# Four-bit weights on eight cores: gathers in groups of four row groups, sums as appended columns, permuted columns, a new front, and GpSimd forming eleven of the tiles

## Chip, cores, metric

The kernel runs on all 8 cores of one Trainium2 chip. Each core computes one of the eight batch rows from start to end and nothing passes between cores. The metric is the device time in microseconds of the slowest core.

## The reference

A gated cross-attention layer followed by a gated feed-forward layer whose weights are stored as four-bit integers. Per core x and ctx are 128 x 512.

```python
def dequant(qweight, scales, qzeros, g_idx):     # 8 four-bit values per int32
    return (w4 - z4[g_idx]) * scales[g_idx]      # z4 is the stored zero plus 1

def attention(key, value, query):
    sim = softmax(einsum('ncs,nds->ncd', key, query) * 128 ** -0.5, axis=1)
    return einsum('ncd,nds->ncs', sim, value)

def ffn(x):
    Wg, Wu, Wd = dequant(gate...), dequant(up...), dequant(down...)   # 512x1376, 512x1376, 1376x512
    return (silu(x @ Wg) * (x @ Wu)) @ Wd

x = x + tanh(g_xattn) * attention(ctx, ctx, layernorm(x))
x = x + tanh(g_ffn) * ffn(layernorm(x))
```

Gate and up have 4 groups of scales and zeros over their rows, down has 10; `g_idx` gives the group of each row and is read at run time.

## The kernel before, in words

The program is written engine by engine: each of TensorE, VectorE, ScalarE, GpSimd and SyncE has a list of instructions written out by hand, and semaphores tie the lists together. An engine works through its list in order.

The 1376 inner columns are cut into three chunks (352, 512 and 512 columns). A tile of weights is 128 rows of one chunk: 24 tiles for gate and up (the list `jobs`: chunk, gate or up, row tile) and 11 for down. To form a tile, TensorE multiplies a one-hot matrix of the rows' groups by a table of scales, which puts each row's scale into PSUM: this is `gather(n)`, a matmul with 32 rows. As bf16 cannot hold an fp32 scale, the table holds each scale as three bf16 parts in 32 rows. VectorE then takes the four-bit values (unpacked in place by `unpack`) minus 8, times the gathered scale: `weight(n)`. Gathers go around a ring of three PSUM banks. The last 6 down tiles go another way: `gather_last` puts their scales into two banks, ScalarE copies them out and centres the words, and GpSimd multiplies.

`project(j)` multiplies the tokens by tile j; an fp32 matmul is two instructions in the trace. The list `GATHERS_AFTER` says how many gathers have been issued after each projection. The zeros of the quantisation are taken into account at the end of each chunk: `sum_tokens` adds up the tokens of each group (`hot_sum`), the sums are split into bf16 parts (`sum_split`), and `zeros_part` multiplies them by a table of zeros times scales, turned by `turn_zero_table`. Down does the same with `sum_down` and `zeros_part_down`.

`form_hidden` writes the gated product of a chunk, with its columns permuted into the order in which the four-bit values are packed, `turn_hidden` transposes it and ScalarE copies it. `project_down` multiplies it by the down tiles in two halves of 256 columns, and `y` is stored by halves.

Ahead of the projections stands the front: both inputs are loaded, VectorE takes the statistics and centres ctx, TensorE transposes both, the scores, the softmax and `x2T` (the tokens after attention, transposed, not yet scaled by the second layernorm) follow. In the same time VectorE makes group indices, one-hots and split scale tables from `consts`, `ints` and `scales`, which are three loads.

Of the kernel before, what the change touches and what calls it, by code (L numbers as in the profile page):

```python
# [12 lines left out]
CORES = 8  # L29
# [15 lines left out]

QUARTER = P // 4
REST = SHORT // PACK - QUARTER
DOWN_TILES = [3, KT, KT]
# [4 lines left out]
LAST = 6  # L53

# [11 lines left out]
LONG_COLS = BLOCKS * GROUPS * GI  # L71
SHORT_COLS = 2 * SHORT_BLOCKS * GI
GU_COLS = LONG_COLS + SHORT_COLS
DOWN_COLS = BLOCKS * GD
Z_COLS = GU_COLS + DOWN_COLS
S_COLS = GU_COLS + GROUPS * DOWN_COLS


C_ROW_GU, C_ROW_D = 0, ROWS
N_IDX = 2 * KT + PICKS  # L80
C_GROUPS = 2 * ROWS
# [3 lines left out]
C_LEFT_D = C_LEFT_GU + 2  # L85
C_COLS = C_LEFT_D + 2
I_IDX, I_SHIFT, I_SHIFT_FOUR, I_SHIFT_ALL, I_NIBBLES, I_ZSHIFT, I_NIBBLE, I_ZQ = 0, *range(N_IDX, N_IDX + 7)
I_COLS = I_ZQ + Z_COLS
DOWN_SUM_ROWS = COMBOS * GD
WARM_UP, WARM_BETWEEN = 18, 4  # L90


GATHERS_BEFORE = 3
GATHERS_AFTER = [5, 6, 8, 9, 11, 13, 14, 16, 17, 18, 19, 21, 22, 23, 24, 25, 26, 27, 28, 29] + [29] * 4
# [11 lines left out]

def build_program():
# [5 lines left out]
    x_order_in = dram("x_order_in", [P, D], F32)  # L113
    ctx_order_in = dram("ctx_order_in", [P, D], F32)
    consts_in = dram("consts_in", [P, C_COLS], F32)
    scales_in = dram("scales_in", [P, S_COLS], F32)
    ints_in = dram("ints_in", [P, I_COLS], I32)
# [4 lines left out]
    with ExitStack() as stack:  # L122
# [3 lines left out]
        def sem(name):  # L126
            return stack.enter_context(nc.semaphore(name))

        x_order, ctx_order = sb("x_order", [P, D], F32), sb("ctx_order", [P, D], F32)
        x_c = sb("x_c", [P, D], F32)  # L130
        consts, ints = sb("consts", [P, C_COLS], F32), sb("ints", [P, I_COLS], I32)
        scale_parts = sb("scale_parts", [P, PARTS, S_COLS], F32)
        zero_parts = sb("zero_parts", [P, PARTS, Z_COLS], F32)
        z4 = sb("z4", [P, Z_COLS], I32)
        z_float = sb("z_float", [P, Z_COLS], F32)
        to_turn = sb("to_turn", [P, 3, BLOCKS, P], BF16)
        zeros_to_turn = sb("zeros_to_turn", [P, 2, BLOCKS, P], BF16)
        table = sb("table", [P, 3, D], BF16)
        zero_table = sb("zero_table", [P, 2, D], BF16)
        last_scales = sb("last_scales", [P, LAST, D], F32)  # L140
        words = [sb(f"words{c}", [P, 2, WIDTH[c]], I32) for c in range(3)]
        down_words = sb("down_words", [P, 4, D], I32)
        w_gu = [sb(f"w_gu{c}", [P, 2, KT, WIDTH[c]], F32) for c in range(3)]
        last_words = sb("last_words", [P, LAST, D], BF16)
        w_down = sb("w_down", [P, DT, D], F32)
        ident = sb("ident", [P, P], F32)
        ident_b = sb("ident_b", [P, P], BF16)
        index = sb("index", [P, 3, N_IDX], F32)
        hot_gu = sb("hot_gu", [P, KT, 2, ROWS], BF16)
        hot_down = sb("hot_down", [P, PICKS, ROWS], BF16)  # L150
        pick_gu = sb("pick_gu", [P, KT, P], BF16)
        pick_down = sb("pick_down", [P, 3, P], BF16)
        ctx_c = sb("ctx_c", [P, D], F32)
        ctxT, xT, x2T = (sb(n, [P, KT, P], F32) for n in ("ctxT", "xT", "x2T"))
        probs = sb("probs", [P, P], F32)
# [5 lines left out]
        table_probe = sb("table_probe", [P, 1], F32)  # L161
        sum_left = sb("sum_left", [P, 3, P], F32)
        down_sum_left = sb("down_sum_left", [DOWN_SUM_ROWS, 3, P], F32)
        hot_sum = sb("hot_sum", [P, KT, P], F32)
        hot_down_sum = sb("hot_down_sum", [P, DT, DOWN_SUM_ROWS], F32)
# [4 lines left out]
        hiddenT = sb("hiddenT", [P, DT, P], F32)  # L170
        y = sb("y", [P, D], F32)

        half_pow, veps1, rstd1, score_scale, neg_max, exp_bias, exp_sum, exp_inv, veps2, rstd2, tanh_scale, h_scale, neg_mean = (
            small[:, n:n + 1] for n in range(13))
# [3 lines left out]
        xT_ps, ctxT_ps, score_ps, x2_ps = psum[:, 0], psum[:, 1], psum[:, 2, 0:P], psum[:, 3]  # L178
        x2T_ps = [psum[:, half, 0:2 * P] for half in range(2)]
        pick_gu_ps = psum[:, 7].bitcast(BF16)[:, 0:KT * P]  # L180
        table_ps = [psum[:, bank].bitcast(BF16)[:, 0:D] for bank in (5, 6, 4)]
        pick_down_ps = psum[:, 4].bitcast(BF16)[:, D:D + 3 * P]
        zero_table_ps = psum[:, 4].bitcast(BF16).rearrange("p (s n) -> p s n", s=2)
        down_ps = [psum[:, bank, 0:HALF] for bank in (1, 2)]
        sums_ps = psum[:, 3, 0:P]

        turn_ps = [psum[:, 5], psum[:, 6], psum[:, 5]]
        down_sums_ps = psum[0:DOWN_SUM_ROWS, 7, 0:P]
        RING = 3

        def acc_bank(c, gu):
            return (2 * c + gu) % 5

        def last_scale_ps(i):
            return psum[:, (2, 4)[i % 2]]

        def gather_bank(n):
            return psum[:, 5 + (n + 1) % RING]


        jobs = [(c, gu, t) for c in range(3) for gu in range(2) for t in range(KT)]
        GU_JOBS = len(jobs)
        RING_JOBS = GU_JOBS + DT - LAST
        scales = scale_parts[:, 0, :]

        def table_place(c, gu):

            base = (ROWS * gu) if c == 1 else (2 * ROWS + ROWS * gu)
            return slice(base, base + ROWS), (1 if c == 0 else 0)

        (first_table, x_order_loaded, ctx_order_loaded, consts_loaded, scales_loaded, ints_loaded, down_loaded, stored,
         warm_made) = (sem(n) for n in (
             "first_table", "x_order_loaded", "ctx_order_loaded", "consts_loaded", "scales_loaded", "ints_loaded",
             "down_loaded", "stored", "warm_made"))
        words_loaded = [sem(f"words{c}_loaded") for c in range(3)]
        (ident_made, ident_b_made, index_step, hot_made, hot_down_made, hot_sum_made, hot_down_sum_made, half_pow_made) = (sem(n) for n in (
            "ident_made", "ident_b_made", "index_step", "hot_made", "hot_down_made", "hot_sum_made", "hot_down_sum_made", "half_pow_made"))
        (hot_turned, pick_copied, pick_down_copied, turn_cleared, parts_made, scales_placed, down_scales_placed) = (
            sem(n) for n in ("hot_turned", "pick_copied", "pick_down_copied", "turn_cleared", "parts_made",
                             "scales_placed", "down_scales_placed"))  # L220
        table_turned, table_copied = [sem(f"table{n}_turned") for n in range(3)], [sem(f"table{n}_copied") for n in range(3)]
        (z_unpacked, zero_step, zeros_placed, zeros_turned, zeros_copied, last_gathered, last_scales_copied, last_words_centred,
         last_formed) = (sem(n) for n in (
             "z_unpacked", "zero_step", "zeros_placed", "zeros_turned", "zeros_copied", "last_gathered", "last_scales_copied",
             "last_words_centred", "last_formed"))
# [15 lines left out]
        def _(sp):  # L241
# [5 lines left out]
            for c in range(3):  # L247
                sp.dma_start(words[c][:, :, :], words_in[c]).then_inc(words_loaded[c], 16)
# [87 lines left out]
        def _(dve):  # L336
# [36 lines left out]
            def scale_part(n):  # L373

                if n == 1:
                    dve.wait_ge(scales_loaded, 16)
                else:
                    dve.wait_ge(parts_made, n - 1)
# [540 lines left out]
```

## Time and profile before

| | |
|---|---|
| median of 2 runs | 68.96 us (67.56 and 70.37) |
| profiled execution | 67.17 us, its span 65.6 us |
| spans of the 8 cores | 64.0 to 65.6 us |
| granted TensorE clock, mean of each core | 0.994 to 1.000 |
| busy: TensorE, VectorE, GpSimd, ScalarE | 59.5, 38.2, 19.2, 18.0 us |
| loads | 3.24 MB read, all in the first 16 us |

Busy time is time in which an engine had an instruction under way on the slowest core. The chain of work is followed back from the last instruction, at each step to what released it or to the instruction before it on its engine; its pieces add up to the span.

### The profile page before, as it was taken

How to read it: one execution, taken by the hardware profiler on the slowest of the kernel's cores; microseconds unless marked ns; L12 is line 12 of the kernel's file. 1: busy time of each engine (PE TensorE's matmuls, PEld its weight loads, DVE VectorE, ACT ScalarE, POOL GpSimd, SP SyncE). 2: the span in 40 equal slices, each digit the busy share in tenths (PEclk: the TensorE clock that was granted, in tenths of full speed). 3: DMA queues.
4: the chain of work that ended last, by engine and by line, in shares of the span. 5: the costliest groups of instructions: out<-in, count | busy, mean ns of one | idle time of the engine just before them, and what ended most of it. 6: DMA issues, size and time to landing. Idle time of an engine off the chain costs nothing.

```text
span 65.6 us, 1005 instructions; the slowest of 8 cores (64.0 to 65.6 us)
## 1 busy us (share of the span) xinstructions
PE 59.5 (91%) x263; PEld 31.8 (49%) x263; DVE 38.2 (58%) x76; ACT 18.0 (27%) x33; POOL 19.2 (29%) x46
## 2 busy tenths in 40 slices
PE   0999767899989999999999999999999999999930
PEld 0678456673423642423232222325368788786600
DVE  1047198859898399988588998558404600023220
ACT  2600563870425142230798000000224000300000
POOL 3960059767942000000299990000000000000000
PEclk9999999999999999999999999999999999999998
DMA  0598899960000000000000000000000000000022
GB/s 0 126 258 116 253 312 340 317 250 10 10 5 0 0 0 0 0 0 0 0 5 0 0 0 0 0 10 0 0 0 0 0 0 0 0 0 0 0 80 80
DMA packets 1589, 3.56 MB, mean 54 GB/s; under 512 B 304, under 2 KB 816, under 8 KB 1456
## 3 DMA queue, kind: packets, MB, share of 16 engines
q1 hardware_dynamic: 1440, 3.38, 18.4%
q10 hardware_dynamic: 144, 0.13, 0.6%
q8 instruction: 2, 0.03, 0.2%
q14 instruction: 3, 0.02, 0.1%
HBM read 3.24 MB, written 0.26 MB: 53 GB/s over the span
## 4 chain that ended last, share of the span: by engine, by line
PE 76%; DMA 8%; DVE 4%; issue 3%; SPq 2%; ACT 1%; DVEq 0%; ACTq 0%
PE psum L668 34%; PE psum L719 16%; PE psum L642 9%; DMA ints<-ints_in 8%; PE psum L708 4%; PE psum L637 2%; PE psum L700 2%; PE psum L789 2%; PE psum L793 2%; PE psum L675 1%; DVE hot_down L369 1%; PE psum L655 1%; PE psum L735 1%; PE psum L684 1%; ACT table L560 1%
## 5 line engine op out<-in xcount | busy, mean ns | idle before, releaser
L668 PE MATMUL psum<-w_gu,x2T 128*128 128x512 f32 (+1 forms) x48 | 24.1, 590 | 0.0
L418 DVE SCALAR_TENSOR_TENSOR w_gu<-words,psum 128x512 f32<-128x512 uint8 (+1 forms) x24 | 14.3, 628 | 2.9 <-PE psum L642 2.4
L719 PE MATMUL psum<-w_down,hiddenT 128*128 128x256 f32 x44 | 11.0, 391 | 0.0
L333 POOL TENSOR_TENSOR w_down<-last_words,last_scales 128x512 f32<-128x512 bf16 x6 | 7.0, 1205 | 12.1 <-ACT last_words L571 12.1
L668 PEld LDWEIGHTS psum<-w_gu,x2T 128*128 128x128 f32 x48 | 7.4, 188 | 6.3 <-issue 6.3
L719 PEld LDWEIGHTS psum<-w_down,hiddenT 128*128 128x128 f32 x44 | 7.9, 189 | 1.6 <-issue 0.5
L642 PE MATMUL psum<-table,pick_gu 32*128 32x512 bf16 (+1 forms) x24 | 7.1, 359 | 0.5 <-ACT table L560 0.2
L584 ACT ACTIVATE hiddenT<-psum 128x512 f32<-128x512 f32 (+1 forms) x3 | 1.7, 561 | 18.3 <-PE psum L700 18.3
L642 PEld LDWEIGHTS psum<-table,pick_gu 32*128 32x128 bf16 x24 | 1.7, 91 | 9.9 <-issue 9.6
L690 PE MATMUL psum<-warm 128*128 128x256 bf16 x22 | 5.0, 418 | 1.6 <-DVE warm L474 1.6
L564 ACT ACTIVATE last_scales<-psum 128x512 f32<-128x512 f32 x6 | 3.6, 597 | 6.6 <-PE psum L655 6.6
L690 PEld LDWEIGHTS psum<-warm 128*128 128x128 bf16 x22 | 3.2, 147 | 2.8 <-issue 1.6
L418 DVE SCALAR_TENSOR_TENSOR w_down<-down_words,psum 128x512 f32<-128x512 uint8 x5 | 3.4, 687 | 1.6 <-PE psum L637 1.5
L571 ACT ACTIVATE last_words<-down_words 128x512 bf16<-128x512 uint8 x6 | 3.3, 619 | 3.1 <-DVE down_words L397 3.1
L466 DVE COPY down_sum_left<-psum 60x128 f32<-60x128 f32 x1 | 0.3, 283 | 6.3 <-PE psum L708 6.3
L429 DVE SCALAR_TENSOR_TENSOR gated<-tanh_g,psum 128x512 f32<-128x512 f32 (+1 forms) x3 | 1.9, 628 | 3.4 <-ACT tanh_g L579 3.4
L708 PE MATMUL psum<-hiddenT,hot_down_sum 128*60 128x128 f32 x22 | 3.0, 279 | 0.0
L708 PEld LDWEIGHTS psum<-hiddenT,hot_down_sum 128*60 128x60 f32 x22 | 2.3, 132 | 0.8 <-issue 0.8
L447 DVE SCALAR_TENSOR_TENSOR hidden<-gated,small,psum 128x512 f32<-128x512 f32 x2 | 2.3, 1144 | 0.6 <-DVE gated L429 0.6
L397 DVE TENSOR_SCALAR down_words<-down_words,ints 128x512 int32<-128x512 int32 (+1 forms) x3 | 2.6, 910 | 0.0
L549 DVE SCALAR_TENSOR_TENSOR y<-psum,tanhs,x 128x256 f32<-128x256 f32 x2 | 1.0, 484 | 2.8 <-PE psum L719 2.8
L397 DVE TENSOR_SCALAR words<-words,ints 128x1024 int32<-128x1024 int32 (+1 forms) x3 | 2.5, 822 | 0.0
(102 smaller groups left out, 64.5 us busy)
## 6 DMA issues: line engine op xcount, KB each, us to landing
words<-words_in SPq DMA_DIRECT2D x2, 512.0 KB, 8.0
down_words<-down_in SPq DMA_DIRECT2D x1, 1024.0 KB, 10.6
words<-words_in SPq DMA_DIRECT2D x1, 352.0 KB, 5.8
ctx_order<-ctx_order_in SPq DMA_DIRECT2D x1, 256.0 KB, 3.1
x_order<-x_order_in SPq DMA_DIRECT2D x1, 256.0 KB, 3.3
out<-y SPq DMA_DIRECT2D x1, 128.0 KB, 1.7
out<-y ACTq DMA_DIRECT2D x1, 128.0 KB, 1.8
scale_parts<-scales_in SPq DMA_DIRECT2D x1, 124.0 KB, 5.2
```

The source lines that it names most:

```text
L333: pool.tensor_tensor(w_down[:, DT - LAST + i, :], last_words[:, i, :], last_scales[:, i, :], ALU.mult).then_inc(last_formed, 1)
L397: dve.tensor_scalar(tile, tile, ints[:, shift:shift + 1], ints[:, I_NIBBLES:I_NIBBLES + 1], ALU.logical_shift_right, ALU.bitwise_and).then ...
L418: dve.scalar_tensor_tensor(out=tile, in0=source.bitcast(U8).rearrange("p (n t) -> p n t", t=4)[:, :, t], scalar=-CENTRE, in1=scale, op0=AL ...
L429: dve.scalar_tensor_tensor(out=gated[:, c % 2, 0:WIDTH[c]], in0=tanh_g[:, c % 2, 0:WIDTH[c]], scalar=1.0, in1=psum[:, acc_bank(c, 0), 0:WI ...
L447: dve.scalar_tensor_tensor(out=hidden[:, FIRST_DOWN[c]:FIRST_DOWN[c] + KT, :].rearrange("p t (h r) -> p t h r", h=2), in0=gate.rearrange(o ...
L564: act.activation(last_scales[:, i, :], last_scale_ps(i), ACT.Copy).then_inc(last_scales_copied, 1)
L571: act.activation(last_words[:, i, :], down_words[:, slot, :].bitcast(U8).rearrange("p (n t) -> p n t", t=4)[:, :, byte], ACT.Copy, bias=-C ...
L642: pe.matmul(gather_bank(n)[:, 0:WIDTH[c]], pick_gu[rows, t, :], table[rows, slot, 0:WIDTH[c]], start=True, stop=True, tile_position=(rows. ...
L668: pe.matmul(psum[:, acc_bank(c, gu), 0:WIDTH[c]], x2T[:, t, :], w_gu[c][:, gu, t, :], start=(t == 0), stop=False)
L690: pe.matmul(psum[:, 4, 0:2 * P], warm[:, 0:P], warm[:, :], start=True, stop=True)
L708: mm = pe.matmul(down_sums_ps, hot_down_sum[:, i, :], hiddenT[:, i, :], start=(i == 0), stop=(i == DT - 1))
L719: mm = pe.matmul(down_ps[half], hiddenT[:, i, :], w_down[:, i, half * HALF:(half + 1) * HALF], start=(i == 0), stop=(i == DT - 1))
```

## The change

- Gathers. A tile's gather uses row group n mod 4 and PSUM bank 4 + n mod 4. `gather_group(g)` issues the four gathers of tiles 4g to 4g+3 one after the other, and waits first until all tiles of the groups before are formed (VectorE) or copied (ScalarE). There are nine groups, the last with three tiles; the lists `GATHERS_BEFORE`, `GATHERS_AFTER` and the ring go. To make this possible each scale table is repeated in four row groups (`four_times`), so that there are seven tables of 128 rows where there were three.
- Tiles. GpSimd forms tiles 3, 7, 11, 15, 19, 23, 27, 30, 31, 33 and 34 (`POOL_TILES`), from scales that ScalarE copied and words that it centred; VectorE forms the other 24.
- Sums. The one-hots of the gate and up groups are appended to the first four gate tiles as 8 more columns, so that the token sums come out of `project`; VectorE widens them, TensorE turns them once and they are split as before. The down one-hots are appended to the down tiles as 10 columns; the down sums are put into spare columns of the third hidden tile, turned again, and meet the zeros, which are in spare rows of that tile's weights. `sum_tokens`, `sum_down`, `zeros_part_down` go.
- Columns. The host permutes the columns of words, scales and zeros, so that the hidden part is written in order.
- Front. Both inputs are transposed as loaded; the means enter the scores as one more matmul (`mean_diag`, `ctx_means`); GpSimd centres ctx; scales, constants and indices are one load, zeros and their shifts another; the down one-hots are made later. The minimum of the negated scores comes with the scaling.
- End. The second half of `y` is written and stored in two pieces.

The core of the diff:

```diff
+POOL_TILES = [3, 7, 11, 15, 19, 23, 27, 30, 31, 33, 34]
+DVE_TILES = [n for n in range(TILES) if n not in POOL_TILES]
...
-        def gather_bank(n):
-            return psum[:, 5 + (n + 1) % RING]
+        def gather_bank(n):
+            return psum[:, 4 + n % GROUPS]
...
+            def gather(n):
+                rows = slice(ROWS * (n % GROUPS), ROWS * (n % GROUPS) + ROWS)
+                if n >= GU_JOBS:
+                    i = n - GU_JOBS
+                    pe.matmul(gather_bank(n), pick_down[rows, i // GROUPS, :], table[rows, 6, :], start=True, stop=True,
+                              tile_position=(rows.start, 0)).then_inc(gathered, 1)
+                    return
+                c, gu, t = JOBS[n]
+                pe.matmul(gather_bank(n)[:, 0:WIDTH[c]], pick_gu[rows, gu, :], table[rows, 2 * c + gu, 0:WIDTH[c]],
+                          start=True, stop=True, tile_position=(rows.start, 0)).then_inc(gathered, 1)
+
+            def gather_group(group):
+                if group:
+                    pe.wait_ge(w_formed, sum(n < GROUPS * group for n in DVE_TILES))
+                    pe.wait_ge(pool_scales_copied, sum(n < GROUPS * group for n in POOL_TILES))
+                pe.wait_ge(table_copied, min(group, 6) + 1)
+                for n in range(GROUPS * group, min(GROUPS * (group + 1), TILES)):
+                    gather(n)
...
             def project(j):
-                pe.wait_ge(w_formed, j + 1)
-                pe.matmul(psum[:, acc_bank(c, gu), 0:WIDTH[c]], x2T[:, t, :], w_gu[c][:, gu, t, :], start=(t == 0), stop=False)
+                wait_formed(j)
+                width = WIDTH[c] + (SUMS if (c, gu) == (0, 0) else 0)
+                mm = pe.matmul(psum[:, acc_bank[c][gu], 0:width], x2T[:, t, :], w_gu[c][gu][:, t, 0:width], start=(t == 0), stop=(t == KT - 1),
+                               skip_group_check=True)
+                return mm
...
+            project(0)
+            project(1)
+            gather_group(1)
+            pe.wait_ge(x2_made, 1)
+            turn_tables((4, 5))
+            project(2)
+            pe.wait_ge(down_scales_placed, 3)
+            turn_tables((6,))
+            project(3).then_inc(summed, 1)
+            project(4)
+            project(5)
+            gather_group(2)
+            pe.wait_ge(sums_copied, 2)
+            pe.wait_ge(table_copied, 7)
+            pe.transpose(turned_sums_ps, sums_wide[:, :, :, :, :].rearrange("p c m r g -> p (c m r g)"), ident[:, :]).then_inc(sums_turned, 1)
+            project(6)
...
+            pe.wait_ge(pick_down_copied, 1)
+            project(16)
+            project(17)
...
+            turn_hidden(1)
+            gather_group(7)
...
+            def form(k):
+                n = POOL_TILES[k]
+                pool.wait_ge(pool_scales_copied, k + 1)
+                pool.wait_ge(pool_words_centred, k + 1)
+                if n < GU_JOBS:
+                    c, gu, t = JOBS[n]
+                    pool.tensor_tensor(w_gu[c][gu][:, t, 0:WIDTH[c]], pool_words[:, k, 0:WIDTH[c]], pool_scales[:, k, 0:WIDTH[c]],
+                                       ALU.mult).then_inc(pool_formed, 1)
+                    return
...
+            for n in (16, 17, 18):
+                weight(n)
+            unpack(flat(down_words[:, 2:4, :]), down_loaded)
+            gate(1)
+            for n in (20, 21, 22):
+                weight(n)
+            form_hidden(1)
+            unpack(down_words[:, 0, :], down_loaded, C_SHIFT_FOUR)
+            unpack(down_words[:, 1, :], down_loaded, C_SHIFT_ALL)
+            for n in (24, 25, 26, 28, 29):
+                weight(n)
```

On TensorE, groups 3, 4 and 7 are followed by a pair of `zeros_part`, and `gather_group(8)` stands behind `project(23)`. On GpSimd, `form(0)` stands behind the first step of the zeros, `form(1)` behind the nine copies into the zero table, `form(3)` behind the second layernorm's scale.

## Rows read from the trace of the kernel before

**Rows 1.** Busy time of the engines, from the page.

```profile
PE 59.5 (91%) x263; PEld 31.8 (49%) x263; DVE 38.2 (58%) x76; ACT 18.0 (27%) x33; POOL 19.2 (29%) x46
```

**Rows 2.** Stretches: length, busy PE, PEld, DVE, ACT, POOL, granted clock, DMA share, GB/s.

```profile
15.60:27.20 11.60, 11.35 (x52) 4.82 (x51) 9.97 (x20) 3.58 (x6) 3.49 (x18) 1.00 0.01 3
27.20:48.10 20.90, 20.90 (x59) 6.48 (x56) 15.88 (x24) 5.76 (x10) 7.01 (x6) 1.00 0.01 1
48.10:63.00 14.90, 14.82 (x77) 11.23 (x76) 3.29 (x6) 1.77 (x3) 0.00 (x0) 1.00 0.02 5
```

**Rows 3.** The chain that ended last, by line, as shares of the span.

```profile
PE psum L668 34%; PE psum L719 16%; PE psum L642 9%; DMA ints<-ints_in 8%; PE psum L708 4%; PE psum L637 2%; PE psum L700 2%; PE psum L789 2%; PE psum L793 2%; PE psum L675 1%; DVE hot_down L369 1%; PE psum L655 1%; PE psum L735 1%; PE psum L684 1%; ACT table L560 1%
```

**Rows 4.** Pieces of that chain in order of time: start, length, what.

```profile
21.75 0.89 PE psum L675 x8
...
26.29 0.53 PE psum L642 x2
26.83 0.55 PE psum L735 x8
...
28.61 1.05 PE psum L668 x2
29.66 0.32 PE psum L642
...
45.79 0.33 PE psum L700 x3
46.12 1.72 PE psum L668 x4
...
48.74 0.80 PE psum L708 x6
...
53.34 1.92 PE psum L719 x8
...
57.43 1.01 PE psum L708 x8
...
60.37 0.21 PE psum L727
```

**Rows 5.** TensorE in order of time: start, length, instructions, idle before.

```profile
32.49 0.39 PE L642 MATMUL psum<-table,pick_gu 32*128 32x512 bf16 x2
32.50 0.39 PE L684 MATMUL psum<-zero_table,sum_left 32*128 32x512 bf16 x1
32.81 1.12 PE L668 MATMUL psum<-w_gu,x2T 128*128 128x512 f32 x2
```

**Rows 6.** From the same chain: the load that the index work waits for.

```profile
2.44 5.42 DMA ints<-ints_in
```

**Rows 7.** The front, engines in order of time.

```profile
8.56 1.13 PE L764 MATMUL psum<-ctxT,xT 128*128 128x128 f32 x8 [0.84 <-ACT ctxT L590]
...
10.06 0.94 DVE L369 TENSOR_TENSOR hot_down<-index,consts 128x384 bf16<-128x384 f32 x1
10.93 0.28 DVE L496 TENSOR_REDUCE small<-psum 128x1 f32<-128x128 f32 x1
...
15.59 0.76 PE L668 MATMUL psum<-w_gu,x2T 128*128 128x352 f32 x2
```

**Rows 8.** ScalarE's copies and centred words: busy us, mean ns; idle before.

```profile
L564 ACT ACTIVATE last_scales<-psum 128x512 f32<-128x512 f32 x6 | 3.6, 597 | 6.6 <-PE psum L655 6.6
L571 ACT ACTIVATE last_words<-down_words 128x512 bf16<-128x512 uint8 x6 | 3.3, 619 | 3.1 <-DVE down_words L397 3.1
```

**Rows 9.** VectorE in order of time, two pairs of weight tiles.

```profile
26.91 1.28 DVE L418 SCALAR_TENSOR_TENSOR w_gu<-words,psum 128x512 f32<-128x512 uint8 x2
...
36.69 1.27 DVE L418 SCALAR_TENSOR_TENSOR w_gu<-words,psum 128x512 f32<-128x512 uint8 x2
```

**Rows 10.** GpSimd's tiles, two unpackings: ns least, median, most; first and last start.

```profile
L333 POOL TENSOR_TENSOR w_down<-last_words,last_scales x6: 1162/1166/1401, 32.4 to 38.0; 128x512 f32<-128x512 bf16 x6
...
L397 DVE TENSOR_SCALAR down_words<-down_words,ints x2: 539/962/1384, 37.9 to 38.3; 128x512 int32<-128x512 int32 x2
```

**Rows 11.** GpSimd in order of time, its last three tiles.

```profile
35.80 3.65 POOL L333 TENSOR_TENSOR w_down<-last_words,last_scales 128x512 f32<-128x512 bf16 x3
```

More of the change, by code:

```diff
@@ new lines, in down_rows, with split, down_weight @@
+        def down_rows(part):
+            return to_turn[:, GU_UNITS:UNITS, :, part * GD:(part + 1) * GD]
+        def split(tile):
+            return tile.rearrange("p (s n) -> p s n", s=2)
+        def down_weight(i, rows=P):
+            return w_down[0:rows, i, :].rearrange("p (s n) -> p s n", s=2)[:, :, 0:HALF]
+        (first_table, x_loaded, ctx_loaded, tables_loaded, zeros_loaded, down_loaded, stored, warm_made) = (sem(n) for n in (
+            "first_table", "x_loaded", "ctx_loaded", "tables_loaded", "zeros_loaded", "down_loaded", "stored", "warm_made"))
@@ L856, in scale_columns @@
[L856 to L867 removed]
+            pe.wait_ge(sum_hot_made, 1)
@@ new lines, in _ @@
+            project(6)
+            pe.wait_ge(zeros_placed, 3 * len(COMBO_RUNS))
+            for slot in range(2):
+                for b in range(SHORT_BLOCKS if slot else BLOCKS):
+                    mm = pe.transpose(zero_table_ps[:, slot, b * P:(b + 1) * P], zeros_to_turn[:, slot, b, :], ident_b[:, :])
+            mm.then_inc(zeros_turned, 1)
+            project(7)
+            pe.wait_ge(sums_split, 1)
+            project(8)
+            project(9)
+            pe.wait_ge(sums_split, 3)
@@ new lines, in _ @@
+            pe.wait_ge(zeros_copied, 1)
+            gather_group(3)
+            for gu in range(2):
+                zeros_part(0, gu).then_inc(projected, 1)
+            project(10)
+            project(11)
+            project(12)
+            gather_group(4)
+            for gu in range(2):
+                mm = zeros_part(1, gu)
+                if gu == 0:
+                    mm.then_inc(projected, 1)
+            project(13)
+            turn_hidden(0)
+            pe.wait_ge(hot_down_made, 1)
@@ new lines, in _ @@
+            project(21)
+            project(22)
+            project(23).then_inc(projected, 1)
+            gather_group(8)
+            pe.wait_ge(down_hot_made, 1)
+            pe.wait_ge(hiddenT_copied, 2)
+            for i in (0, 1):
+                wait_formed(GU_JOBS + i)
+                for half in range(2):
+                    down_half(i, half)
+            pe.matmul(down_ps[0][:, HOT:SECOND], hiddenT[:, 2, :], w_down[:, 2, HOT:SECOND], start=False, stop=False, skip_group_check=True)
@@ new lines, in _ @@
+            for i in (3, 4):
+                wait_formed(GU_JOBS + i)
+                for half in range(2):
+                    down_half(i, half)
+            turn_hidden(2)
+            for i in (5, 6):
+                wait_formed(GU_JOBS + i)
+                for half in range(2):
+                    down_half(i, half)
+            pe.wait_ge(hiddenT_copied, 3)
+            for i in range(7, DT):
+                wait_formed(GU_JOBS + i)
+                mm = down_half(i, 0)
+            mm.then_inc(down_summed, 1)
```

920 lines of the change are left out of this document (436 added, 484 removed).

## The prediction

> **What bounds the kernel now.** I read the busy shares first, then the chain that ended last, then that chain in order of time, then the other engines in the same stretches. TensorE is busy 59.5 of 65.6 us [rows 1], and from the first projection at 15.6 us to the last product at 63 us it hardly stops: 11.35 of 11.60, 20.90 of 20.90 and 14.82 of 14.90 us [rows 2]. The chain is one of TensorE lines: projections 34%, down products 16%, gathers 9%, sums 4% [rows 3]. So a microsecond taken from TensorE behind 15.6 us is a microsecond of time until another engine is late, and VectorE is next: 9.97 and 15.88 us busy in the two stretches up to 48.1 us, 25.9 of 32.5 [rows 2].
>
> What TensorE pays for is to be seen in the chain's pieces [rows 4]. Two projections of 512 columns with nothing between them take 1.72 us, 0.86 each. With a gather behind it a projection has 1.05 and the gather 0.32: one visit to a 32-row gather costs 1.05 + 0.32 - 0.86 = 0.51 us, of which only 0.32 is the gather; the rest is lost in going over to the 32-row form. A second gather in the same visit adds 0.21 (0.53 for two). And what stands in other row groups runs beside it: at 32.49 us two gathers and a product with the zero table begin, and the next projection begins at 32.81, as after one [rows 5].
>
> The profiled execution took 67.17 us, 1.57 more than its span. The two timed runs, 67.56 and 70.37, have 68.96 as median; I sum against the profiled one and the faster run, which lie 0.6% apart. About 2% is what a measurement of this kernel can tell from no change.
>
> **The gathers.** Before, twenty projections have a visit behind them. Stretch 15.6 to 48.1 us: 32.5 in all; 8 projections of 352 columns (0.86 x 352/512 = 0.59) and 16 of 512 columns make 18.5; token sums 0.89, turning the zero table 0.55, turning the first hidden part 0.33 [rows 4]. That leaves 12.2 us for the visits. After, tiles come in groups of four, each in a row group and a bank of its own; group 0 lies ahead of the first projection, so eight visits remain, 8 x 0.51 = 4.1. The trace shows three products together, never four: a fourth costs between nothing and 0.21 a visit, 0 to 1.7 in all; I take nothing, as three cost nothing. The three pairs of zero products stand behind a group whose four row groups are in use: 0.21 each, 0.6.
>
> **What else is put between the projections.** Twelve table turnings (eight zero turnings took 0.55, so 0.8), seven zero turnings (0.5), one turning of sums (0.1), two hidden turnings (0.33 and 0.44 by the same piece, three and four tiles), three of the down picks (0.2), four of the down zeros (0.44): 2.8 us. New sum: 18.5 + 4.1 + 0.6 + 2.8 = 26.0 against 32.5, a gain of 6.5 us if TensorE never waits. The token sums become eight columns on four projections, about 0.05 us by width.
>
> **The down phase.** It has 14.8 us from 48.1 to 62.9. The three pieces of sums (the first 0.80, the last 1.01, three in all) are 2.8, the two zero products 0.4 [rows 4]; both go. In come ten columns on the first halves (a half of 256 columns is 1.92/8 = 0.24 an instruction, so 0.01 each, 0.2 in all), one product of ten columns (0 to 0.5, taken as 0.2 since its two weight loads remain), one turning of the last tile with a copy on each side. That copy chain has two down tiles of second halves for each hand-over, 0.96 us of cover; without it about 1 us is bare. One hidden turning (0.44) has moved ahead. So 14.8 - 2.8 - 0.4 - 0.4 + 0.2 + 0.2 = 11.6, a gain of 3.2 us. The store in three pieces (SyncE waits for the last) moves the end by -0.3 to +0.3; I take 0.
>
> **The front.** Now the scores are ready at 9.7 us, and VectorE comes to them at 10.93, behind the index work that waited for the integers until 7.86 us [rows 6, 7]; the first projection is at 15.59. After, context and x are turned as they arrive, the means enter as one more product, scales, constants and indices come in one load in third place, the down one-hots leave the front, and the probabilities no longer stand behind 0.94 us of one-hots [rows 7]. What the trace cannot show is when that load lands. If like the integers, at 7.9, I count scale rest, two index steps, last parts, index step and one-hots (about 2 us on VectorE), the exponential behind a table copy, four table copies of 0.6 on ScalarE [rows 8] ahead of the x copies, and come to a first projection at 14.2, 1.4 us earlier. If at 6 us, at 12.4, 3.2 us earlier. The new load stands in front of the place of the integers, so I take 13.1, 2.5 us earlier. The outer bounds are 0 (GpSimd, with a longer clearing, two scale copies and the context's centring ahead of TensorE's turnings, eats it) and 3.2.
>
> TensorE alone: 65.6 - 6.5 - 3.2 - 2.5 = 53.4 us of span, 55.0 of time. That is a floor.
>
> **Who is late then.** VectorE's 25.9 us [rows 2] lose five weight tiles (29 become 24; 0.60 each by two in 1.28 us [rows 9]), 3.0, and gain the last gate and hidden part, which move in ahead of the down phase (1.4), widened sums and another zero step (1.0): about 25, against TensorE's 26.0. ScalarE makes eleven centred tiles and eleven scale copies, 22 instructions of 0.55 to 0.60 [rows 8] where it had twelve. The engines are level, and there is one set of four banks: group g+1 may only be gathered when three tiles of group g are formed and one is copied, and VectorE sits still until then. TensorE keeps the order of its queue, so the next projections stand behind a gather that waits. Walking the four queues in program order by these durations, TensorE waits at three places: project(3) for GpSimd's first tile, which stands behind the zero unpacking (0.4), project(16) for the down picks that ScalarE copies late (0.5), and the gather of group 7, because VectorE's unpackings and the second hidden part stand ahead of its tiles (0.7). That is 1.6 us: 55.0 of span.
>
> **The rule that speaks against it.** GpSimd's six multiplications took 1162 to 1401 ns, and of the two same unpackings that VectorE began at 37.89 us one took 539 and the other 1384 ns, while GpSimd was at work from 35.80 to 39.45 [rows 10, 11]. So an unpacking beside a GpSimd tile can cost 0.85 us more. Weight tiles keep their pace: two took 1.28 us before GpSimd began, and two 1.27 beside it, at 36.69 us [rows 9]. After, GpSimd forms eleven tiles, from early on, and four unpackings and the down one-hots lie in that time: 0 to 5 x 0.85 = 4.3 us on an engine without slack; below 0 is excluded, as no row shows an unpacking that is faster beside GpSimd. In the walk, 0.6 for each of the five makes the wait at group 7 3.6 us instead of 0.7, and the whole 58 us of span. I take the middle, somewhat above it for semaphore hops that the walk leaves out: 3.9 us of waits in all, 57.3 us of span, **58.9 us**.
>
> The Trainium skill, "SBUF — State Buffer", section "Who interferes with whom", says that the port pair shared by the two engines is an exclusive lock held for a whole instruction, that a copy or tensor_scalar in a two-port mode needs it, and that an instruction with at most one SBUF input outside those modes does not. The trace agrees in the one unpacking that waited and in the weights that did not. By that rule the wait is half a tile on the mean and a whole one at most; the last is the second price of rival (c).
>
> **The rivals.** (a) The forecast: waits of 2.5 to 5.5 us, 57.5 to 60.5; chance 0.45. (b) A clean hand-over: unpackings mostly miss GpSimd's tiles and the tables land early; 53.4 + 1.6 - 0.5 of span, 56.1 of time, 55.3 to 57.5; for it speaks that of the two unpackings beside GpSimd one lost nothing; chance 0.2. (c) The lockstep binds: the groups wait in turn for VectorE, ScalarE's copies and GpSimd's early tiles (its first two have the zero work between them, some nine small copies), 0.25 us at each of eight groups on top of the full 4.3: 53.4 + 1.6 + 4.3 + 2 of span, 62.9; or each of the five instructions waits for a whole tile, 1.17 us [rows 10], 58 + 5 x 0.57 of span, 62.4; 60.5 to 63.5; chance 0.2. (d) The four gathers do not run together, so that the change does not do what it says: 3 x 0.21 in eight visits and more in the front, 5 us: 64; the three that began together speak against it [rows 5]; chance 0.07. (e) About the old time, front late and (c) and (d) partly: chance 0.05. (f) Slower: TensorE's clock. The granted clock is 1.00 in all stretches from 15.6 us [rows 2], its upper level, 2.4 GHz, and in those stretches TensorE never pauses for long. After it does, at groups 6 to 8 by up to 3.6 us. Should the clock fall to its lower level there, what is left (down phase and the last projections, 14 us of products) doubles its time; from about 8 us of products at the lower level the gain is gone, and with all 14 the time is 73 us. Against it: the waits are split by projections; chance 0.03.
>
> **How the numbers follow.** The likeliest is (a), 58.9. Cutting the range at 55.5 and 63.0 leaves out (d), (e), (f) and the ends of (b) and (c), 0.2 in all. Faster by over 2%: (a) to (d), 0.92; within 2%: (e), 0.05; slower: (f), 0.03.
>
> **What would show it.** Right: four gather products beginning within 0.05 us of one another and the next projection some 0.32 behind them, nine such places; the first projection at 12.4 to 14.2 us; a down phase of about 11.6 us with no sums products in it; VectorE over 85% busy from there to the last hidden part; single unpackings of over 1 us beside GpSimd tiles; TensorE's longest wait at group 7, for VectorE. Wrong: gathers one after the other by 0.21; a first projection at 15.6 or later, which takes 2.5 us back; waits of TensorE over 6 us in sum, for GpSimd or ScalarE rather than VectorE, which makes (c) true; a granted clock under 1.00 in the last third. The step that I trust least is the sum of waits, as three queues were walked.

## The result, and the profile after

After: 57.98 us (median of 11 runs, 57.62 to 59.82); before, on the same chips: 67.64 us (10 runs). The ratio is 0.861, 95% interval [0.856, 0.866]. Slow executions, such as the one of 59.82 us in which one core's clock is on record with 0.971, are left out of the ratios here and below. The profiled execution took 58.19 us, its span 56.7. The change is 8.9 us of span, and here is where it came from, each stretch of the slowest core beside the forecast:

| stretch | before, us | after, us | change | forecast |
|---|---|---|---|---|
| to the first projection | 15.59 | 14.27 | -1.3 | -2.5 |
| first projection to the first down product | 32.5 | 28.66 | -3.8 | -2.6 (-6.5 and 3.9 of waits) |
| down products | 14.84 | 10.71 | -4.1 | -3.2 |
| last product to the end | 2.67 | 3.06 | +0.4 | 0 |

The two stretches in the middle repeat to 0.1 us over the eight cores of either kernel; the first and the last do not. The first projection begins between 13.95 and 15.59 us before and between 13.35 and 14.35 after; the end takes 2.7 to 2.8 us before and 2.7 to 3.1 after.

The page of after, busy time and the chain by engine, to be held against [rows 1, 3]: TensorE has lost 11.3 us of work, GpSimd gained 4.9 and ScalarE 6.9, and VectorE now has 20% of the chain, where it had 4% (the last line, from the page of before).

```profile
PE 48.2 (85%) x249; PEld 28.9 (51%) x249; DVE 33.7 (60%) x69; ACT 24.9 (44%) x51; POOL 24.1 (43%) x51
...
PE 38%; DVE 20%; issue 16%; DMA 9%; POOL 9%; SPq 1%; DVEq 1%; POOLq 0%
...
PE 76%; DMA 8%; DVE 4%; issue 3%; SPq 2%; ACT 1%; DVEq 0%; ACTq 0%
```

Stretches of after, columns as [rows 2]: front, projections up to the third group, the others, down products, end.

```profile
8.40:14.27 5.87, 4.22 (x39) 3.16 (x39) 3.99 (x13) 3.44 (x11) 3.07 (x8) 1.00 0.95 294
14.27:24.64 10.37, 9.77 (x54) 4.90 (x54) 7.92 (x18) 5.35 (x10) 6.40 (x17) 1.00 0.03 9
24.64:42.93 18.29, 16.87 (x68) 6.80 (x66) 15.80 (x24) 10.25 (x19) 8.39 (x11) 1.00 0.01 1
42.93:53.23 10.30, 10.30 (x53) 8.91 (x51) 1.52 (x3) 2.48 (x5) 2.28 (x2) 1.00 0.00 0
53.23:56.70 3.47, 0.41 (x2) 0.01 (x1) 1.03 (x3) 0.00 (x0) 0.00 (x0) 0.95 0.25 76
```

In the second and third TensorE is busy 26.64 of 28.66 us and waits 2.02. In the third VectorE is nearly level with it, busy for 15.80 of 18.29 us against 16.87. The waits themselves, TensorE's rows (total, times, longest):

```profile
PE psum L651 <- POOL to_turn L293: 1.3, 1, 1.3
PE psum L658 <- DVE w_down L413: 0.7, 1, 0.7
PE psum L662 <- DVE w L405: 0.5, 1, 0.5
PE psum L685 <- POOL w L266: 0.4, 2, 0.3
```

TensorE in order of time: the turning of the first table, four groups, and projections behind one of them. It answers to [rows 5].

```profile
9.71 0.33 PE L651 MATMUL psum<-ident_b,to_turn 128*128 128x128 bf16 x3 [1.34 <-POOL to_turn L293]
...
27.42 0.40 PE L662 MATMUL psum<-table,pick_gu 32*128 32x512 bf16 x4
27.65 0.38 PE L693 MATMUL psum<-zero_table,sum_left 32*128 32x512 bf16 x2
...
32.23 0.40 PE L662 MATMUL psum<-table,pick_gu 32*128 32x512 bf16 x4 [0.49 <-DVE w L405]
...
35.85 0.40 PE L658 MATMUL psum<-table,pick_down 32*128 32x512 bf16 x4
36.17 1.98 PE L685 MATMUL psum<-w,x2T 128*128 128x512 f32 x4
39.29 0.40 PE L658 MATMUL psum<-table,pick_down 32*128 32x512 bf16 x4 [0.69 <-DVE w_down L413]
```

Four gathers begin together and take 0.40 us, as long as one, and the next projections follow 0.32 behind them (35.85 to 36.17). Group 7, at 39.29, has the longest wait behind the front, for VectorE.

The chain of after in the front and in the down phase, answering to [rows 4, 6] (start, length, what):

```profile
1.98 5.07 DMA table_words<-tables_in
...
9.02 0.55 POOL to_turn L293
...
9.71 0.33 PE psum L651 x3
...
10.31 0.95 PE psum L745 x8
11.26 0.26 PE psum L662 x4
11.52 0.55 PE psum L651 x8
12.07 0.99 PE psum L754 x8
13.06 0.88 PE psum L759 x2
...
43.00 1.96 PE psum L706 x8
...
47.38 4.42 PE psum L706 x20
```

### The profile page after: what moved, and what is told of

It reads as the page before. It is cut to its first block, busy times and chain, and to the rows that moved or that the text cites. A ratio compares the mean times of both kernels' runs of the same rounds, so it can differ in the third digit from the quotient of the medians.

```text
span 56.7 us, 1008 instructions; the slowest of 8 cores (55.4 to 56.7 us)
## 1 busy us (share of the span) xinstructions
PE 48.2 (85%) x249; PEld 28.9 (51%) x249; DVE 33.7 (60%) x69; ACT 24.9 (44%) x51; POOL 24.1 (43%) x51
## 4 chain that ended last, share of the span: by engine, by line
PE 38%; DVE 20%; issue 16%; DMA 9%; POOL 9%; SPq 1%; DVEq 1%; POOLq 0%
PE psum L706 17%; PE psum L685 9%; DMA table_words<-tables_in 9%; DVE w L405 7%; DVE w_down L413 2%; PE psum L662 2%; DVE gated L425 2%; PE psum L651 2%; PE psum L754 2%; PE psum L745 2%; POOL w L266 2%; PE psum L759 2%; POOL zeros_to_turn L320 1%; DVE words L392 1%; DVE down_words L392 1%
## 5 line engine op out<-in xcount | busy, mean ns | idle before, releaser
L685 PE MATMUL psum<-w,x2T 128*128 128x512 f32 (+2 forms) x48 | 21.3, 566 | 0.8 <-POOL w L266 0.4
L685 PEld LDWEIGHTS psum<-w,x2T 128*128 128x128 f32 x48 | 8.2, 191 | 8.3 <-issue 7.4
L405 DVE SCALAR_TENSOR_TENSOR w<-words,psum 128x512 f32<-128x512 uint8 (+1 forms) x18 | 10.4, 625 | 1.8 <-PE psum L662 1.6
L706 PE MATMUL psum<-w_down,hiddenT 128*128 128x266 f32 (+1 forms) x40 | 9.6, 388 | 0.0
L549 ACT ACTIVATE pool_scales<-psum 128x512 f32<-128x512 f32 (+1 forms) x11 | 6.3, 572 | 4.6 <-PE psum L662 3.5
L269 POOL TENSOR_TENSOR w_down<-pool_words,pool_scales 128x512 f32<-128x512 bf16 x5 | 5.7, 1164 | 5.7 <-ACT pool_scales L549 5.7
L266 POOL TENSOR_TENSOR w<-pool_words,pool_scales 128x512 f32<-128x512 bf16 (+1 forms) x6 | 6.4, 1063 | 4.2 <-ACT pool_scales L549 4.2
L561 ACT ACTIVATE pool_words<-words 128x512 bf16<-128x512 uint8 (+1 forms) x6 | 3.6, 597 | 4.5 <-DVE words L392 4.5
L413 DVE SCALAR_TENSOR_TENSOR w_down<-down_words,psum 128x512 f32<-128x512 uint8 (+1 forms) x6 | 3.9, 685 | 1.2 <-PE psum L658 1.1
L662 PE MATMUL psum<-table,pick_gu 32*128 32x512 bf16 (+1 forms) x24 | 2.2, 361 | 0.7 <-DVE w L405 0.5
```

The source lines that it names most:

```text
L266: pool.tensor_tensor(w_gu[c][gu][:, t, 0:WIDTH[c]], pool_words[:, k, 0:WIDTH[c]], pool_scales[:, k, 0:WIDTH[c]], ALU.mult).then_inc(pool_f ...
L269: pool.tensor_tensor(down_weight(n - GU_JOBS), split(pool_words[:, k, :]), split(pool_scales[:, k, :]), ALU.mult).then_inc(pool_formed, 1)
L405: dve.scalar_tensor_tensor(out=w_gu[c][gu][:, t, 0:WIDTH[c]], in0=byte(words[c][:, gu, :], t), scalar=-CENTRE, in1=gather_bank(n)[:, 0:WID ...
L413: dve.scalar_tensor_tensor(out=down_weight(i, rows), in0=split(byte(down_words[0:rows, slot, :], t)), scalar=-CENTRE, in1=split(gather_ban ...
L549: act.activation(pool_scales[:, k, 0:width], gather_bank(n)[:, 0:width], ACT.Copy).then_inc(pool_scales_copied, 1)
L561: act.activation(pool_words[:, k, 0:width], source, ACT.Copy, bias=-CENTRE).then_inc(pool_words_centred, 1)
```

## The experiments

Most ratios below rest on three or four executions, the last three on six. Where a difference in time is small, the stretch from the first projection to the down phase is given too; it takes 28.60 to 28.66 us on the eight cores of the changed kernel.

**What the visits are worth.** Theory of the forecast: what counts is how often TensorE goes over to the 32-row form, and that four stand beside one another. In the first kernel groups 1 to 7 are gathered in two visits of two, in the second all four from one row group (each tile takes the scales of the first tile of its group).

```diff
-            gather_group(1)
+            gather_group(1, 0)      # two tiles
             ...project(2)
+            gather_group(1, 1)      # the other two
```

> The changed kernel with each of groups 1 to 7 gathered in two visits of two tiles, the second behind the next projection. Theory (the visit is what the grouping saves): a visit costs TensorE 0.4 to 0.5 us, so seven more cost 2.9 to 3.6 us of its time; it idled 2.0 us between first and last projection, part of which takes some up: 1.5 to 3 us slower than the changed kernel (57.98), so 59.5 to 61. Rival (the hand-over between engines sets the pace, not TensorE's visits): under 0.7 us, as the first two banks are handed over no later and the waits hide the rest.

```diff
-                rows = slice(ROWS * (n % GROUPS), ROWS * (n % GROUPS) + ROWS)
+                rows = slice(0, ROWS)
```

> The changed kernel with all gathers from the first row group: the four of a group still go to four banks in one visit but can't run beside one another, and every tile takes the scales of its group's first tile. Theory (running together is a part of the gain of its own): three more in a line of 0.15 (352 columns) or 0.21 us each in nine groups, 5.2 us of TensorE, of which idle time takes up to 2: 3 to 5 us slower, 61 to 63. Rival (the saved visits are the gain and one tile is all that the others wait for): under 1.5 us.

Two visits: 58.55 us, ratio to before 0.872 [0.866, 0.878], against 0.861 for the change. The rival is right: seven more visits cost 0.6 us of time by the medians, with intervals that touch, and 0.25 us of the stretch from first projection to down phase, which takes 28.9 us on every core. Its row shows why:

```profile
14.79:43.69 28.90, 28.87 (x119) 11.78 (x120) 22.19 (x41) 14.97 (x29) 13.90 (x28) 1.00 0.01 2
```

TensorE is busy 28.87 us there, 2.2 more than after the change (0.32 a visit, where 0.4 to 0.5 was expected), but it hardly waits: the 2.0 us of waits paid for the visits. One row group: 59.88 us, 0.895 [0.886, 0.903]. Its gathers stand in line, 1.03 us for four instead of 0.40:

```profile
19.99 1.03 PE L662 MATMUL psum<-table,pick_gu 32*128 32x512 bf16 x4
```

TensorE's work in the stretch grew by 3.6 us (30.2 of 30.24 busy), the stretch by 1.6 and the time by 1.9, less than the 3 to 5 expected; again the waits gave way. So the row groups do what they are for, and about half of what they save is spent in waiting.

**The sums.** Put back as 22 products of 128 columns in the down phase, beside the appended columns:

```diff
+            def old_sums(c):
+                for i in range(FIRST_DOWN[c], FIRST_DOWN[c] + DOWN_TILES[c]):
+                    pe.matmul(psum[0:60, 7, 0:P], ident[:, 0:60], hiddenT[:, i, :], start=(i == 0), stop=(i == DT - 1))
```

> The changed kernel with 22 more products of 128 columns by a 60-column stationary in the down phase, in the places of the old down sums; their result goes to a bank that nobody reads. Theory (TensorE alone sets the down phase, busy 10.30 of 10.30 us): their full 2.5 to 2.8 us come on top, 60.5 to 60.8. Rival (the last hidden part and its copies set the down phase): what lies ahead of that part is hidden, about 1 us or less.

61.24 us, 0.913 [0.911, 0.916]: 3.3 us more by the medians, where 2.5 to 2.8 was expected. In the trace the down phase is 3.1 us longer on every core. Pieces of the chain:

```profile
42.94 0.80 PE psum L841 x6
...
45.81 1.01 PE psum L841 x8
...
49.23 1.77 PE psum L706 x8
50.99 1.01 PE psum L841 x8
52.01 2.85 PE psum L706 x12
```

The sums themselves take 2.82 us, the whole term. The other 0.3 is lost in the products around them: the twenty that ran unbroken in 4.42 us take 1.77 + 2.85 = 4.62 with a piece of sums between them.

**GpSimd's tiles.** Theory: the waits come from GpSimd standing beside VectorE. GpSimd's multiplications are cut to one column (ScalarE writes those tiles' scales straight into the weights; the words stay out of them).

```diff
-                    pool.tensor_tensor(w_gu[c][gu][:, t, 0:WIDTH[c]], pool_words[:, k, 0:WIDTH[c]], pool_scales[:, k, 0:WIDTH[c]],
+                    pool.tensor_tensor(w_gu[c][gu][:, t, 0:1], pool_words[:, k, 0:1], w_gu[c][gu][:, t, 0:1],
```

> The changed kernel with GpSimd's eleven multiplications cut to one column each; ScalarE writes the scales straight into those tiles, so the words are left out of them. Theory (GpSimd costs by standing beside VectorE: one step of the sum split took 1.24 instead of 0.34 us, the down one-hots 1.42 instead of 0.94, one unpacking 1.22 instead of 0.81, 1.8 us in all, and by its tiles being late): VectorE's path through groups 4 to 7 gets shorter, 0.8 to 1.5 us faster than the changed kernel (57.98). Rival (these lie in gaps of VectorE): under 0.4 us. Second rival (the prediction's full 4.3 us is there): over 2 us.

55.85 us, 0.832 [0.822, 0.842]: 2.1 us less, more than the 0.8 to 1.5 expected, and 2.3 in the stretch. VectorE's instructions in question, first after the change (with three weight tiles for comparison), then here:

```profile
21.50 1.24 DVE L450 SCALAR_TENSOR_TENSOR sum_left<-sum_left,table_words 128x128 f32<-128x128 bf16 x1
...
26.45 1.42 DVE L373 TENSOR_TENSOR hot_down<-index,table_words 128x384 bf16<-128x384 f32 x1
...
29.05 0.81 DVE L392 TENSOR_SCALAR words<-words,table_words 128x1024 int32<-128x1024 int32 x1
...
31.77 1.22 DVE L392 TENSOR_SCALAR down_words<-down_words,table_words 128x1024 int32<-128x1024 int32 x1
...
37.05 1.88 DVE L413 SCALAR_TENSOR_TENSOR w_down<-down_words,psum 128x512 f32<-128x512 uint8 x3
```

```profile
21.32 0.34 DVE L450 SCALAR_TENSOR_TENSOR sum_left<-sum_left,table_words 128x128 f32<-128x128 bf16 x1
...
25.59 0.55 DVE L373 TENSOR_TENSOR hot_down<-index,table_words 128x384 bf16<-128x384 f32 x1
...
30.04 0.81 DVE L392 TENSOR_SCALAR down_words<-down_words,table_words 128x1024 int32<-128x1024 int32 x1
```

Three of them differ by 0.90, 0.87 and 0.41, 2.2 us in sum; the unpacking at 29.05 has no tile beside it and keeps its 0.81. Each of the three begins while GpSimd multiplies and ends 0.14 to 0.56 us behind that tile (22.74 behind 22.60, 27.87 behind 27.46, 32.99 behind 32.43). GpSimd after the change:

```profile
21.43 1.17 POOL L266 TENSOR_TENSOR w<-pool_words,pool_scales 128x512 f32<-128x512 bf16 x1
...
26.30 1.16 POOL L266 TENSOR_TENSOR w<-pool_words,pool_scales 128x512 f32<-128x512 bf16 x1
...
31.27 1.16 POOL L266 TENSOR_TENSOR w<-pool_words,pool_scales 128x512 f32<-128x512 bf16 x1 [2.99 <-ACT pool_scales L549]
...
37.23 1.17 POOL L269 TENSOR_TENSOR w_down<-pool_words,pool_scales 128x512 f32<-128x512 bf16 x1 [2.44 <-ACT pool_scales L549]
```

The three weight tiles from 37.05 us, beside the tile at 37.23, keep 0.63 each.

This kernel also has its GpSimd tiles earlier, so that the 0.4 us for which TensorE waited for them are gone too; it does not tell the two apart. The next one moves a single instruction, the down one-hots, from beside a GpSimd tile to where GpSimd forms none and VectorE waited for 0.65 us.

```diff
+            down_one_hots()
             widen_sums()
...
-            down_one_hots()
             gate(0)
```

> The changed kernel with VectorE's down one-hots moved from behind tile 14 to behind tile 6, where VectorE waited 0.65 and 0.49 us. Theory (between group 3 and group 7 VectorE sets the pace and TensorE waits 1.4 us for it): 0.7 to 1.3 us faster, 56.7 to 57.3. Rival (the gathers' turn-taking sets the pace and gives the time back elsewhere): under 0.3 us.

56.91 us, 0.848 [0.839, 0.857], 1.1 us less by the medians (the intervals touch) and in the stretch, and the one-hots take what they took without GpSimd. This time GpSimd is the late one: its two steps of the zeros at that time take 1.16 us, and 0.81 after the change (last line).

```profile
18.45 0.55 DVE L373 TENSOR_TENSOR hot_down<-index,table_words 128x384 bf16<-128x384 f32 x1
...
18.04 1.16 POOL L310 TENSOR_TENSOR zero_parts<-zero_parts 128x88 f32<-128x88 f32 x2
...
17.39 0.81 POOL L310 TENSOR_TENSOR zero_parts<-zero_parts 128x88 f32<-128x88 f32 x2
```

The gain has parts that this run does not separate: the 0.87 us lost beside the tile, the 0.55 of the instruction itself, which now fall into a wait, and the sum split, whose two steps meet GpSimd differently here (0.45 and 0.65 us instead of 1.24 and 0.34).

**Fewer tiles for GpSimd.** Tiles 3, 7 and 11 go back to VectorE; ScalarE's copies for them go, and its later table copies move up.

```diff
-POOL_TILES = [3, 7, 11, 15, 19, 23, 27, 30, 31, 33, 34]
+POOL_TILES = [15, 19, 23, 27, 30, 31, 33, 34]
```

> The changed kernel with tiles 3, 7 and 11 formed by VectorE again, so that GpSimd forms eight. Theory (GpSimd's early tiles cost what they save: TensorE waits 0.43 us for two of them and VectorE's sum split stands 0.90 us behind the third, against 0.43 + 0.43 + 0.60 us of VectorE's time): within 0.5 us of the changed kernel, 57.5 to 58.5. Rival (eleven tiles are needed because VectorE has no time left): 0.8 to 1.5 us slower.

57.89 us, 0.861 [0.855, 0.868]: no difference in time. The stretch is shorter, though, 28.0 us on six cores and 27.3 on two: in it GpSimd's early tiles, with the copies that they need, cost somewhat more than they give.

**The front.** GpSimd's scale of the scores ahead of its table copies; then, with that, the products of the centred tokens right behind the scores.

```diff
-            pool.wait_ge(tables_loaded, 16)
-            ...gu_rows(0) copy
             pool.tensor_tensor(score_scale, veps1, half_pow, ALU.pow).then_inc(pool_ln1, 1)
+            pool.wait_ge(tables_loaded, 16)
+            ...gu_rows(0) copy
```

> The changed kernel with GpSimd's two steps of the score scale moved ahead of its first copy into the scale tables, where it idled for the load. Theory (the front gained 1.3 instead of 2.5 us because TensorE waited 1.34 us for GpSimd's second copy, which stands behind these steps): the copy ends about 1.0 us earlier and the first projection with it, 0.6 to 1.1 us faster, 56.9 to 57.4. Rival (the landing of the tables at 7.05 us and VectorE's chain behind it set the front): 0 to 0.3 us.

```diff
             pe.matmul(score_ps, mean_diag[:, :], ctx_means[:, :], start=False, stop=True).then_inc(scored, 1)
+            pe.wait_ge(x_centred, 1)
+            for t in range(KT): ...x_neg products, which stood behind turn_tables((1,))
```

> The changed kernel with GpSimd's score scale ahead of its copies, as in the run with the scale first, and besides it the eight products that put the centred tokens into PSUM directly behind the scores, where TensorE idled. Theory (in the front TensorE's own queue sets the pace from the moment that the one-hots are there): 0.95 us leave that queue, of which the wait for the probabilities leaves 0.5 to 0.9 us, 57.1 to 57.5. Rival (probabilities and the table copies of ScalarE come no earlier): under 0.3 us.

Neither gained: 57.75 us, 0.862 [0.854, 0.871], and 58.21 us, 0.865 [0.859, 0.872]. In the first the table is turned at 8.93 us instead of 9.71, but TensorE then stands for the index one-hots, and the first projection begins at 14.18 (13.15 to 14.18 over the cores, no clear gain on 13.35 to 14.35):

```profile
8.93 0.33 PE L651 MATMUL psum<-ident_b,to_turn 128*128 128x128 bf16 x3 [0.19 <-DVE to_turn L382]
9.77 0.27 PE L739 MATMUL psum<-ident_b,hot_gu 128*128 128x128 bf16 x2 [0.51 <-DVE hot_gu L366]
```

In the second the table is turned at 9.86, behind the moved products; then the gather waits for ScalarE's table copy, and the products of the probabilities with ctx wait for VectorE's last step on these; the projection begins at 14.16 (13.93 to 14.19):

```profile
10.96 0.33 PE L662 MATMUL psum<-table,pick_gu 32*128 32x352 bf16 x4 [0.48 <-ACT table L543]
...
12.09 1.13 PE L754 MATMUL psum<-probs,ctx_neg 128*128 128x128 f32 x8 [0.18 <-DVE probs L485]
```

**The end.** The first half of the last tile earlier, and the second half stored in one piece.

```diff
-                down_half(i, 1)                          # 9, 10
-            down_half(2, 0, ...); down_half(2, 1, ...)
+            down_half(9, 1); down_half(2, 0, ...); down_half(10, 1); down_half(2, 1, ...)
-            for quarter in range(2):
-                store_part(down_ps[1], HALF + quarter * P, HALF + (quarter + 1) * P, HALF)
+            store_part(down_ps[1], HALF, D, HALF)
```

> The changed kernel with the last down tile's first half ahead of another tile's second half, so that the first half of the result is written while TensorE still works, and the second half written and stored in one piece by ScalarE's queue. Theory (the end got 0.8 us longer, since both halves are done together and SyncE's second store stands behind its first): 0.4 to 0.8 us faster. Rival (the stores' landing of 1.9 to 2.0 us sets the end and a larger last store takes longer): 0 to 0.2 us.

It has no ratio; its executions took 58.19 to 60.56 us. From the last product to the end its cores take 2.7 to 2.9 us (2.7 to 3.1 after the change), but the down phase takes 11.04 instead of 10.71, since TensorE stands for the last tile's copy. By these rows nothing is gained.

**Together.** All moves in one kernel: the front's (the tokens' products now behind the first table's turning), the early one-hots, two unpackings of the down words in the gap behind the second statistics, and the end (the last tile turned one product earlier). Then the same without the front's moves, then the two edits on VectorE's order alone.

```diff
             bn_aggr(2)
+            unpack(down_words[:, 0, :], down_loaded, C_SHIFT_FOUR)
+            unpack(down_words[:, 1, :], down_loaded, C_SHIFT_ALL)
...
             form_hidden(1)
-            unpack(down_words[:, 0, :], down_loaded, C_SHIFT_FOUR)
-            unpack(down_words[:, 1, :], down_loaded, C_SHIFT_ALL)
```

> The changed kernel with five moves at once: the score scale ahead of GpSimd's copies; the centred tokens' products right behind the first table's turning; the down one-hots behind tile 6; the two unpackings of the last chunk's down words from behind the second hidden part to a gap of VectorE behind the second statistics; and the end with the last tile's first half and its turning earlier, stored in two pieces. Theory (each takes a wait of TensorE that the traces show): 0.3 to 0.5 in the front, 0.9 to 1.2 by the one-hots, 0.4 to 0.7 at group 7 by the unpackings, 0.3 at the end, so 1.9 to 2.7 us faster than the changed kernel, 55.3 to 56.1. Rival (TensorE's 26.6 us of products between first and last projection are near, and what one wait gives another takes): no more than the one-hots gave by themselves, 56.8 to 57.1.

> The run with five moves without the two of the front. Theory (the front's moves give 0.3 to 0.5 us of their own): slower than that run by as much. Rival (the front is set by the landing of the tables, the index chain and TensorE's queue behind it): within 0.2 us of it.

> The changed kernel with the moved one-hots and the two moved unpackings alone: its front and its end are those of the changed kernel. Theory (the end's moves give nothing, since the wait for the last tile's copy comes in where a later store was saved): within 0.2 us of the run without the front's moves (56.92, 0.844 of before). Rival (0.3 us lie in the end): slower than that run by 0.3 to 0.6 us.

56.62 us, 0.843 [0.838, 0.849]; 56.92 us, 0.844 [0.839, 0.850]; 56.66 us, 0.841 [0.834, 0.849]. The first is 1.4 us below the change, where 1.9 to 2.7 was expected. The three are one time, and their stretch is 27.1 to 27.2 us on every core: the moves of the front and of the end give nothing that can be measured, and the two edits on VectorE all of it. The last kernel is 2.3% below the change by the medians (56.66 against 57.98), its interval clear of the change's. Its stretch from first projection to down phase:

```profile
14.37:41.48 27.11, 26.45 (x119) 11.71 (x119) 22.39 (x42) 15.52 (x29) 15.39 (x28) 1.00 0.01 3
```

27.1 us instead of 28.7, with 0.7 of waits instead of 2.0.

## Why the prediction came out as it did

**Right: what bounds the kernel, and the mechanism.** TensorE's work in the middle was forecast at 26.0 us and measured at 26.64; four gathers cost as one, which no row of before could show. The time, 58.2, is that of case (a), but its waits (2.5 to 5.5) are not: with 2.0 the hand-over lies between (a) and the clean one of (b). Rivals (c), (d) and (f) did not happen: 2.0 us of waits, four gathers together, a granted clock of 1.00 from 8.4 to 53.2 us. Two of the signs missed narrowly: the first projection came at 14.27 us (12.4 to 14.2), and VectorE was busy for 83% of the time from there to the last hidden part (over 85%).

**Mis-sized: the waits, 2.0 instead of 3.9 us.** Of the three waits of the walk, group 7's was there with 0.69; project(3) waited 0.16 for GpSimd's first tile instead of 0.4, and project(7) 0.27 for its second; the one at project(16) for the down picks was not there, and one at group 5 (0.49) was not foreseen. The cause was right as far as the runs go: without GpSimd's long multiplications 2.1 us go, and one moved instruction is worth about 1.1, a part of which is the wait that it fills. But which instructions suffer was off. Five were priced at up to 0.85 each; of the four unpackings only one stood beside a tile and lost 0.41, the one-hots lost 0.87, and the split of the sums, not named at all, 0.90. (The 0.94 of the one-hots in [rows 7] was no undisturbed price either: GpSimd copied in that time, and without GpSimd they take 0.55.) "Weight tiles keep their pace" held.

The rule in the Trainium skill, "SBUF — State Buffer", section "Who interferes with whom", was weighed for unpackings; another clause of the section, that an instruction of VectorE with two SBUF inputs contends with one of GpSimd that reads SBUF, is what the trace shows here: the one-hots and the sum split have two SBUF inputs each, and took 1.42 instead of 0.55 and 1.24 instead of 0.34.

**Mis-sized: the front, 1.3 instead of 2.5 us.** The load landed at 7.05 us, between the two cases of the working; between them the projection would have begun at 13.4. It began at 14.27. What failed is the path: the count went along VectorE and ScalarE and had GpSimd only in its outer bound. The chain shows GpSimd's second copy until 9.57 and from 9.71 on 4.2 us of TensorE's own queue without a pause. The two front experiments each freed one of these, and the next stood ready: index one-hots, ScalarE's copies, TensorE's order. How much all three together would give stays open.

**Mis-sized: the down phase, 4.1 instead of 3.2 us.** The sums were right: 2.82 us, the same when put back. The step that failed is that the sum kept the down products as they were, plus 0.2 for their ten columns. The 44 instructions took 10.49 us in before and take 9.97 in after. In before five of their six pieces stand behind a product of 60 columns or 60 rows, and such a piece takes about 0.19 us more: eight took 1.92 behind the sums [rows 4] and, behind a turning:

```profile
55.70 1.73 PE psum L719 x8
```

In after the first eight, behind the last gathers, lose as much, the next eight, behind the ten-column product, about 0.1, and twenty run unbroken in 4.42. The run with the sums put back shows the same loss, 0.20 for one break. Most of what is left is the hidden turning that moved ahead, 0.59 us in before and priced at 0.4.

**The end: +0.4 instead of 0 on the slowest core,** outside the bounds given. Over the eight cores the medians are 2.73 us before and 2.88 after, +0.15, which is inside them: the 3.06 is in part the chance of one core. One piece fewer did not bring it back measurably.

The errors partly cancel: the front lost 1.2 and the end 0.4, waits and down phase gave 1.9 and 0.9, and TensorE's work in the middle took 0.6 back. That the time came within 1 us of the forecast is in part luck.

## What to carry to other kernels

Where TensorE is the bound and another engine is almost level, price an edit by what is left of it after the waits: pairs instead of fours took 2.2 us of TensorE's time and at most 0.6 of the kernel's. Work taken from a stretch in which TensorE never waits, like the sums, is worth its full length and a little more where it broke up other products. When GpSimd takes over tiles, look first at the instructions of VectorE that read two operands from SBUF, and put them where GpSimd forms no tile and VectorE waits anyway. Moving such an instruction, and two unpackings into another wait, was all that beat the change here with the work left whole.

## What the runs showed of the hardware that was not expected

A VectorE instruction of 0.34 us on 128x128 took 1.24 beside a GpSimd multiplication of 1.17 us: what an instruction loses here goes by what is left of the GpSimd tile when it begins, not by its own size. The three began with 1.10, 1.01 and 0.66 us of the tile left and lost 0.90, 0.87 and 0.41. Four 32-row products of 512 columns in four row groups took 0.40 us, and in one row group 1.03. Down products behind a product of 60 columns lose about 0.19 us: eight took 1.92 instead of 1.73.
